# Two phases for sequence 1's stacks, maxima split on GpSimd between pieces of ternary work, v's row means at step 4

## The chip, the cores and the metric

The kernel runs on all 8 cores of one Trainium2 chip. Each core works on two of the 16 sequences and none talks to another. The metric is the device time of the slowest core in microseconds (us), a median over runs.

## The reference

Two pre-norm transformer layers on x (16 x 256 x 128, fp32), 16 heads of 8 features:

```python
x = x + attn0(layernorm(x))      # softmax(q k^T * 8**-0.5) v, then Wp
x = x + ffn0(layernorm(x))       # linear plus pooled low-rank part
x = x + attn1(layernorm(x))      # linear attention with elu + 1
x = x + ffn1(layernorm(x))       # relu^2 between two ternary ("bitlinear") matrices
# bitlinear: scale = mean |w| per row; tern = clip(round(w / scale), -1, 1)
# ffn1's hidden layer adds gate * (x v^T fast_b^T u^T)
```

What matters here is attn0. Its q and k are kept at more than bf16 precision by splitting each value into three bf16 parts, high (part 0), middle (part 1) and low (part 2), and multiplying six pairs of parts; and it subtracts the row maximum inside the score product.

## The kernel before, in words

**Stacks.** For sequence n, `q_stack[n]` and `k_stack[n]` hold, in each half of the 128 partitions, six groups of eight rows (8 features): each group has one part of q and one part of k, as `Q_SLOTS` and `K_SLOTS` say, so one bf16 product over 48 rows sums all six pairs of parts. Four more rows carry the negated row maxima, as two bf16 parts each, in q_stack and ones in k_stack.

Sequence 0's stacks are made on the core by TensorE products with 0/1 matrices (`spread`) and copies on ScalarE. **Sequence 1's go through DRAM.** SyncE's queue (SP) writes the parts to `qk_parts` in `write_parts` (line 374, six DMAs, rows of 512 bytes; a part stands in DRAM once for every group that uses it, 768 KB in all) and reads them back as stacks (lines 392 and 393, four DMAs of 48 rows of 4 KB, 192 KB each). TensorE waits for all four at head 16.

**The loop.** `plan()` writes out one order for all engines. Steps s = 0 to 31 each take head m = s for the maxima: two products into a ring of three PSUM banks (line 1009, TensorE), then `tensor_reduce` on VectorE (line 746). Head e = s - 13 follows with scores (line 1021, TensorE) and exp (line 611, ScalarE). The score product of e = 0 stands in step 13, after m = 13's first product. Heads are handled in groups of four. For group g the maxima are rounded to bf16 (`round_max`, line 755), the rest is taken (`rest_max`, line 760), TensorE turns both (`send_max`, line 1045, at step 4g + 7), ScalarE copies them (line 547) and SP sends 4 KB to four partitions of q_stack (line 399), before e = 4g at step 4g + 13. Between the heads, TensorE also takes the products of probabilities and v (line 1061).

**Beside the loop** (`BESIDE`, `PREP`): GpSimd (POOL) prepares the ternary weights as one stretch from step 18: `scales` (lines 444 to 448) waits for `abs_sum` from VectorE (lines 737 and 739), then ten compares of 128 or 512 columns (lines 456 and 457) and two subtractions (line 460). The row means of `v` (line 728 on VectorE, 465 and 467 on POOL) stand at step 11, and TensorE's `lowrank` (line 970) at step 12 waits for them. After the loop comes sequence 1's tail, a chain through all later layers. Each engine executes its own instructions strictly in order.

Of the kernel before, what the change touches and what calls it, by code (L numbers as in the profile page):

```python
# [49 lines left out]
Q_SLOTS = [slice(0, 5, 2), slice(1, 4, 2), slice(5, 6)]  # L50
K_SLOTS = [slice(3, 6), slice(1, 3), slice(0, 1)]
# [9 lines left out]
SEND_AFTER = (1, 2, 4)  # L61
# [28 lines left out]
BESIDE = [("high", 1), ("spread_k", 1), ("spread_q", 1), ("middle", 1), ("spread_odd", 1), ("pooled", 0), ("x_bp", 0), ("v", 0),  # L90
          ("spread_k", 2), ("spread_q", 2), ("spread_odd", 2), ("spread_k", 3), ("spread_q", 3), ("spread_odd", 3), ("stack", 1),
          ("centre", 0), ("lowrank", 0), ("scales", 0)]
# [7 lines left out]
def plan():  # L100

    last = N * H
    steps = [(None, None, [(name, n)]) for name, n in
             [("warm_up", 0), ("consts", 0), ("make_spread", 0), ("stats", 0), ("apply", 0), ("fill", 2), ("turned", 0), ("stats", 1), ("make_spread", 1),
              ("qk", 0), ("apply", 1), ("fill", 2), ("high", 0), ("middle", 0), ("turned", 1), ("spread_first", 0), ("make_spread", 2), ("qk", 1)]]
# [24 lines left out]


def two_layer_kernel(nc, x, xT, w1, w2, w3, w4, ident_in, face_max, spread_in, out):
    ctx = ExitStack()
    with ctx:
# [12 lines left out]
        parts_dram = nc.dram_tensor("qk_parts", (2, GROUPS, P, S), BF16, kind="Internal").ap()  # L150
# [122 lines left out]
        parts_out, stack_in = sem("parts_out"), sem("stack_in")  # L273
# [28 lines left out]
        PART_WRITES = 2 * 3  # L302
        STACK_READS = 4
# [47 lines left out]
        def _(sp):  # L351
# [16 lines left out]
            def write_parts(part):  # L368

                for a, slots in enumerate((Q_SLOTS, K_SLOTS)):  # L370
                    sp.wait_ge((part_hi, part_mid, part_lo)[part], 2 + a + 1)
                    dst = parts_dram[a, slots[part]].rearrange("g p s -> p g s")
                    src = parts[1][:, a, part:part + 1, :].broadcast_to(dst.shape)
                    sp.dma_start(dst, src).then_inc(parts_out, 16)
# [10 lines left out]
            def stack(_):  # L385

                sp.wait_ge(parts_out, 16 * PART_WRITES)
                src = parts_dram.rearrange("a g (d h j) s -> a h (g d) j s", h=2, j=PAIRS)
# [16 lines left out]
            run_plan(stages={"high": high_part, "middle": lower_parts, "stack": stack, "send_max": send_max, "out": store})  # L405
# [3 lines left out]
        def _(pool):  # L409
# [31 lines left out]
            def scales():  # L441
# [8 lines left out]
            def ternary():  # L450

                pool.wait_ge(half_done, 2)
                for c in range(HC + 1):
                    m, cols = (0, tile_of(c)) if c < HC else (1, slice(0, HID))
                    src = w3_sb[:, m * HID:(m + 1) * HID][:, cols]
                    pool.tensor_scalar(tern_pos[:, m, cols], src, half_scale[:, c:c + 1], row_scale[:, c:c + 1], ALU.is_gt, ALU.mult).then_inc(tern_signs, 1)  # L456
                    pool.tensor_scalar(tern_neg[:, m, cols], src, neg_half[:, c:c + 1], row_scale[:, c:c + 1], ALU.is_lt, ALU.mult).then_inc(tern_signs, 1)  # L457
                for m in range(2):
                    pool.wait_ge(tern_signs, 2 * (HC + m))
                    pool.tensor_tensor(tern[:, m, :], tern_pos[:, m, :], tern_neg[:, m, :], ALU.subtract).then_inc(tern_done, 1)  # L460
# [8 lines left out]
            def fc_means(_):  # L469
# [4 lines left out]
                pool.wait_ge(tern_done, 1)  # L474
# [41 lines left out]
            def ternary_weights(_):  # L516
                scales()
                ternary()

            run_plan(stages={"stats": inv_std("a0"), "apply": apply, "middle": low_part, "make_spread": make_spread, "pooled": pooled, "x_bp": x_plus_bp,  # L520
                             "lowrank_means": lowrank_means, "fc_means": fc_means,
                             "scales": ternary_weights, "x1": inv_std("f0"), "x2turn": x2turn})
# [126 lines left out]
        def _(dve):  # L649
# [46 lines left out]
            def high_part(n):  # L696
# [33 lines left out]
            def fc_means(_):  # L730
                dve.wait_ge(tern_done, 1)
# [16 lines left out]

            def group_max(g):
                return neg_max[:, g, :, :].rearrange("p t (j h) -> p t j h", h=2)  # L750

            def round_max(g):

                dve.wait_ge(max_done, (g + 1) * GROUP)
                nc.vector.tensor_copy(neg_max_parts[:, g, :, :, :, 0], group_max(g)).then_inc(max_hi, 1)

            def rest_max(g):

                dve.wait_ge(max_hi, g + 1)
                nc.vector.tensor_tensor(neg_max_parts[:, g, :, :, :, 1], group_max(g), neg_max_parts[:, g, :, :, :, 0], ALU.subtract).then_inc(max_lo, 1)  # L760
# [125 lines left out]
        def _(pe):  # L886
# [97 lines left out]
            def proj_turn(half):  # L984
                pe.wait_ge(tern_done, 2)
# [255 lines left out]
```

## Time and profile before

| | us |
|---|---|
| median of 3 runs (lowest, highest) | 85.88 (85.64, 89.05) |
| the profiled execution | 85.89 |
| its span, slowest core (all cores) | 84.3 (82.2 to 84.3) |
| PE, DVE, ACT, POOL busy | 72.9, 60.1, 45.7, 34.8 |

The span runs from the first to the last instruction of a core; 1.6 us of the profiled time lie around it. The profile's engines are PE (TensorE products), PEld (its weight loads), DVE (VectorE), ACT (ScalarE), POOL (GpSimd) and SPq (SyncE's queue). An instruction's row gives its start, its time, its line and, in brackets, how long its engine was idle before it and what ended that.

### The profile page before, as it was taken

How to read it: one execution, taken by the hardware profiler on the slowest of the kernel's cores; microseconds unless marked ns; L12 is line 12 of the kernel's file. 1: busy time of each engine (PE TensorE's matmuls, PEld its weight loads, DVE VectorE, ACT ScalarE, POOL GpSimd, SP SyncE). 2: the span in 40 equal slices, each digit the busy share in tenths (PEclk: the TensorE clock that was granted, in tenths of full speed). 3: DMA queues.
4: the chain of work that ended last, by engine and by line, in shares of the span. 5: the costliest groups of instructions: out<-in, count | busy, mean ns of one | idle time of the engine just before them, and what ended most of it. 6: DMA issues, size and time to landing. Idle time of an engine off the chain costs nothing.

```text
span 84.3 us, 2054 instructions; the slowest of 8 cores (82.2 to 84.3 us)
## 1 busy us (share of the span) xinstructions
PE 72.9 (86%) x531; PEld 46.2 (55%) x531; DVE 60.1 (71%) x188; ACT 45.7 (54%) x100; POOL 34.8 (41%) x56
## 2 busy tenths in 40 slices
PE   2997899986938999999988999999994997889970
PEld 1333477755715555554434465438772774867950
DVE  3858878999872779978877067467549989837650
ACT  0745559965853786577773958943350435220700
POOL 5963249996030001899999605820003340000000
PEclk9999999999997599999999999999999999888888
DMA  0987994642287000000000000000000000001001
GB/s 2 241 155 175 224 269 170 190 128 69 45 218 119 0 2 8 2 4 2 2 0 10 0 2 4 0 8 0 0 0 0 0 0 4 4 8 62 0 0 62
DMA packets 3451, 4.61 MB, mean 55 GB/s; under 512 B 376, under 2 KB 2712, under 8 KB 3432
## 3 DMA queue, kind: packets, MB, share of 16 engines
q1 hardware_dynamic: 3008, 3.95, 17.9%
q10 hardware_dynamic: 432, 0.53, 3.5%
q8 instruction: 5, 0.08, 0.5%
q14 instruction: 6, 0.05, 0.2%
HBM read 3.40 MB, written 1.05 MB: 53 GB/s over the span
## 4 chain that ended last, share of the span: by engine, by line
PE 69%; DVE 12%; issue 7%; DMA 3%; POOL 3%; ACT 1%; DVEq 0%; POOLq 0%; ACTq 0%
PE pv_bank L1061 11%; PE max_bank L1009 10%; PE score_bank L1021 10%; PE turn_max_bank L1045 3%; DMA x_sb<-x 3%; PE score_bank L940 3%; PE max_bank L888 3%; PE max_bank L1166 3%; PE max_bank L1111 2%; POOL rstd_a L431 2%; PE score_bank L1158 2%; PE pv_bank L888 1%; PE score_bank L931 1%; PE score_bank L1166 1%; DVE neg_max L746 1%
## 5 line engine op out<-in xcount | busy, mean ns | idle before, releaser
L746 DVE TENSOR_REDUCE neg_max<-max_bank 128x2 f32<-128x512 f32 x32 | 21.4, 687 | 4.8 <-PE max_bank L1009 4.6
L611 ACT ACTIVATE probs<-score_bank 128x512 f32<-128x512 f32 x32 | 18.1, 593 | 7.6 <-PE score_bank L1021 7.5
L1009 PE MATMUL max_bank<-k_stack,q_stack 128*128 128x256 bf16 x64 | 15.0, 289 | 0.3 <-DVE neg_max L746 0.3
L1021 PE MATMUL score_bank<-q_stack,k_stack 128*128 128x256 bf16 x64 | 14.7, 288 | 0.1
L1061 PE MATMUL pv_bank<-probs,v_hat 128*32 128x256 f32 x128 | 10.0, 390 | 0.2 <-issue 0.2
L1009 PEld LDWEIGHTS max_bank<-k_stack,q_stack 128*128 128x128 bf16 x64 | 6.1, 101 | 5.7 <-issue 3.8
L1069 PE MATMUL max_bank<-blank 128*128 128x512 bf16 x17 | 6.2, 522 | 1.6 <-DVE blank L651 1.6
L1021 PEld LDWEIGHTS score_bank<-q_stack,k_stack 128*128 128x128 bf16 x64 | 6.1, 103 | 2.6 <-issue 1.7
L431 POOL TENSOR_TENSOR rstd_f<-var_eps_f,half_pow 128x2 f32<-128x2 f32 x2 | 1.4, 712 | 12.4 <-DVE var_eps_f L671 12.4
L506 POOL TENSOR_SCALAR spread<-spread_base 128x768 bf16<-128x768 bf16 x2 | 4.4, 2202 | 2.8 <-DVE parts L708 2.8
L456 POOL TENSOR_SCALAR tern_pos<-w_sb,half_scale,row_scale 128x128 f32<-128x128 f32 (+1 forms) x5 | 5.3, 1054 | 0.2 <-POOL neg_half L448 0.2
L457 POOL TENSOR_SCALAR tern_neg<-w_sb,neg_half,row_scale 128x128 f32<-128x128 f32 (+1 forms) x5 | 5.3, 1063 | 0.0
L547 ACT ACTIVATE neg_maxT<-turn_max_bank 4x512 bf16<-4x512 bf16 x8 | 4.6, 574 | 0.7 <-PE turn_max_bank L1045 0.7
L1061 PEld LDWEIGHTS pv_bank<-probs,v_hat 128*32 128x32 f32 x128 | 2.6, 108 | 3.9 <-issue 3.7
L940 PE MATMUL score_bank<-parts,spread 128*128 128x256 bf16 x36 | 4.7, 272 | 0.0
L1069 PEld LDWEIGHTS max_bank<-blank 128*128 128x128 bf16 x17 | 2.1, 128 | 4.5 <-issue 4.4
L431 POOL TENSOR_TENSOR rstd_a<-var_eps_a,half_pow 128x2 f32<-128x2 f32 x4 | 2.9, 718 | 3.6 <-DVE var_eps_a L671 3.6
L575 ACT ACTIVATE k_stack<-score_bank 48x512 bf16<-48x512 f32 x6 | 3.5, 590 | 1.1 <-PE score_bank L940 1.0
L858 DVE TENSOR_TENSOR hid<-hid 128x256 f32<-128x256 f32 x8 | 3.3, 418 | 1.0 <-ACT hid L639 0.8
L625 ACT ACTIVATE kq_exp<-kq,minus_one 128x256 f32<-128x256 f32 x4 | 2.0, 509 | 3.5 <-DVE kq L813 3.4
L1045 PE MATMUL turn_max_bank<-ident_bf,neg_max_parts 128*4 128x128 bf16 x32 | 3.3, 228 | 0.7 <-DVE neg_max_parts L760 0.7
L940 PEld LDWEIGHTS score_bank<-parts,spread 128*128 128x128 bf16 x36 | 3.3, 97 | 0.8 <-issue 0.3
(230 smaller groups left out, 151.3 us busy)
## 6 DMA issues: line engine op xcount, KB each, us to landing
w_sb<-w SPq DMA_DIRECT2D x1, 904.0 KB, 7.8
w_sb<-w SPq DMA_DIRECT2D x1, 512.0 KB, 8.9
qk_parts<-parts SPq DMA_DIRECT2D x2, 192.0 KB, 2.8
k_stack<-qk_parts SPq DMA_DIRECT2D x2, 192.0 KB, 4.3
q_stack<-qk_parts SPq DMA_DIRECT2D x2, 192.0 KB, 4.6
w_sb<-w ACTq DMA_DIRECT2D x1, 258.0 KB, 5.2
x_sb<-x SPq DMA_DIRECT2D x2, 128.0 KB, 3.0
xT_sb<-xT SPq DMA_DIRECT2D x1, 256.0 KB, 9.1
```

Source lines behind the costliest of these rows:

```text
L431: pool.tensor_tensor(rstd[t][n][:, :], var_eps[t][n][:, :], half_pow[:, :], ALU.pow).then_inc(ln_rstd[t], 1)
L456: pool.tensor_scalar(tern_pos[:, m, cols], src, half_scale[:, c:c + 1], row_scale[:, c:c + 1], ALU.is_gt, ALU.mult).then_inc(tern_signs, 1)
L457: pool.tensor_scalar(tern_neg[:, m, cols], src, neg_half[:, c:c + 1], row_scale[:, c:c + 1], ALU.is_lt, ALU.mult).then_inc(tern_signs, 1)
L547: nc.scalar.activation(dst, src, ACT.Copy).then_inc(signal, 1)
L611: nc.scalar.activation(probs[:, e % PROBS_RING, :], score_bank[e % RING][:, :], ACT.Exp, scale=SCALE).then_inc(exp_done, 1)
L746: nc.vector.tensor_reduce(neg_max[:, m // GROUP, :, m % GROUP], max_bank[m % RING][:, :].rearrange("p (t s) -> p t s", t=TT), AX.X, ALU.ma ...
L940: ins = nc.tensor.matmul(spread_bank[c][a][:, tile_of(i, S)], spread[:, c * CHUNK + i, a, part, :], parts[0][:, a, part, :], start=(part = ...
L1009: return nc.tensor.matmul(out_cols, q_stack[n][:, j, tile_of(t)], k_stack[n][:, half, j, :], start=True, stop=True)
L1021: return nc.tensor.matmul(score_bank[e % RING][:, tile_of(t, S)], k_stack[n][:, half, j, tile_of(t)], q_stack[n][:, j, :], start=True, sto ...
L1045: ins = nc.tensor.transpose(bank[0:4, tile_of(TT * j + t)], neg_max_parts[:, g, t, j].rearrange("p h a -> p (h a)"), ident_bf[:, :])
L1061: ins = nc.tensor.matmul(pv_bank[32 * c:32 * c + 32, b * S:(b + 1) * S], v_hat[n][:, t, a, 4 * b + c, :], probs[:, (g * GROUP + c) % PROBS ...
L1069: nc.tensor.matmul(prep_bank[0][:, :], blank[:, 0:P], blank[:, :], start=True, stop=True)
```

## The change

Three things. (a) `IN_DRAM`: `qk_parts` holds each of sequence 1's parts fewer times: q's copies are 2, 2 and 1, k's 1, 1 and 1 (512 KB instead of 768). The order of the six groups in a stack is new, with the four groups of high and middle parts first. The stacks are read in two phases: `upper_stack` (four DMAs, groups 0 to 3, once the high and middle parts are in DRAM), placed ahead of group 0's `send_max` on SP, and `low_stack` (four DMAs, groups 4 and 5) behind it. k's upper groups are read with a source that repeats (`broadcast_to([2, 2, ...])`), q's low groups with a source that takes DRAM copies 0 and 4 (`[0:5:4]`). (b) `round_max` and `rest_max` move from VectorE to GpSimd, both one step after a group's last head. The ternary work is cut into sixteen pieces, one for each of steps 18 to 33, and group g's rounding stands at step 4g + 4 among them. (c) v's row means move from step 11 to step 4; `x_bp` from step 2 to 14; the second use of the high parts on VectorE becomes a stage `rest` of its own, in the same place.

```diff
-Q_SLOTS = [slice(0, 5, 2), slice(1, 4, 2), slice(5, 6)]
-K_SLOTS = [slice(3, 6), slice(1, 3), slice(0, 1)]
+Q_SLOTS = [(0, 1, 4), (2, 3), (5,)]
+K_SLOTS = [(0, 2, 5), (1, 3), (4,)]
+IN_DRAM = [(slice(0, 2), slice(2, 4), slice(4, 5)), (slice(1, 2), slice(2, 3), slice(0, 1))]
-SEND_AFTER = (1, 2, 4)
+SEND_AFTER = (1, 1, 4)
-          ("spread_k", 2), ("spread_q", 2), ("spread_odd", 2), ("spread_k", 3), ("spread_q", 3), ("spread_odd", 3), ("stack", 1),
-          ("centre", 0), ("lowrank", 0), ("scales", 0)]
-BESIDE_AT = (0, 1, 1, 1, 1, 2, 2, 3, 4, 5, 5, 8, 9, 9, 9, 10, 12, 18)
+          ("spread_k", 2), ("spread_q", 2), ("spread_odd", 2), ("upper_stack", 1), ("spread_k", 3), ("spread_q", 3), ("spread_odd", 3), ("low_stack", 1),
+          ("centre", 0), ("lowrank", 0), ("x_bp", 0), ("scales", 0)] + [("tern", i) for i in range(16)]
+BESIDE_AT = (0, 1, 1, 1, 1, 1, 2, 3, 4, 5, 5, 6, 6, 8, 8, 8, 10, 12, 14, 18) + tuple(range(18, 34))
-PREP_AT = (11, 38.0, 45.5, 49.0, 51.0, 52.0)
+PREP_AT = (4, 38.0, 45.5, 49.0, 51.0, 52.0)
-        parts_dram = nc.dram_tensor("qk_parts", (2, GROUPS, P, S), BF16, kind="Internal").ap()
+        parts_dram = nc.dram_tensor("qk_parts", (2, 5, P, S), BF16, kind="Internal").ap()
-                for half in range(2):
-                    rows = slice(half * HALF, half * HALF + ROWS)
-                    sp.dma_start(k_stack[1][rows, half], src[1, half]).then_inc(stack_in, 16)
-                    sp.dma_start(q_stack[1][rows], src[0, half]).then_inc(stack_in, 16)
+            def in_dram(a, half):
+                return parts_dram[a].rearrange("c (d h j) s -> h c d (j s)", h=2, j=PAIRS)[half]
+            def upper_stack(_):
+                sp.wait_ge(upper_out, 16 * 4)
+                sp.wait_ge(set_by_pool, POOL_SETS)
+                for half in range(2):
+                    rows = stack_rows(half, 0, 4)
+                    k_src = in_dram(1, half)[1:3].unsqueeze(0).broadcast_to([2, 2, DK, PAIRS * S])
+                    sp.dma_start(k_stack[1][rows, half].rearrange("p j s -> p (j s)"), k_src).then_inc(stack_in, 16)
+                    sp.dma_start(q_stack[1][rows].rearrange("p j s -> p (j s)"), in_dram(0, half)[0:4]).then_inc(stack_in, 16)
+            def low_stack(_):
+                sp.wait_ge(low_out, 16 * 2)
+                for half in range(2):
+                    rows = stack_rows(half, 4, 2)
+                    sp.dma_start(k_stack[1][rows, half].rearrange("p j s -> p (j s)"), in_dram(1, half)[0:2]).then_inc(stack_in, 16)
+                    sp.dma_start(q_stack[1][rows].rearrange("p j s -> p (j s)"), in_dram(0, half)[0:5:4]).then_inc(stack_in, 16)
-            def ternary():
...
+            def ternary(i):
+                m, c = i // 8, i % 8 // 2
+                cols = tile_of(c) if m == 0 else half_of(i % 4 // 2)
+                rows = c if m == 0 else HC
+                if i == 0:
+                    pool.wait_ge(half_done, 2)
...
+            def round_max(g):
+                pool.wait_ge(max_done, (g + 1) * GROUP)
+                pool.tensor_copy(neg_max_parts[:, g, :, :, :, 0], group_max(g)).then_inc(max_hi, 1)
+            def rest_max(g):
+                pool.wait_ge(max_hi, g + 1)
+                pool.tensor_tensor(neg_max_parts[:, g, :, :, :, 1], group_max(g), neg_max_parts[:, g, :, :, :, 0], ALU.subtract).then_inc(max_lo, 1)
```

Pieces 0 to 7 are compares of 128 columns, 8 to 11 compares of 256, 12 to 15 subtractions of 256.

## Rows read from the trace of the kernel before

**Rows 1.** The slowest core's span and its mean granted TensorE clock:
```profile
core 4: 84.3 us, clock 0.950
```

**Rows 2.** The page's part 4: what the chain that ended last consists of:
```profile
PE 69%; DVE 12%; issue 7%; DMA 3%; POOL 3%; ACT 1%; DVEq 0%; POOLq 0%; ACTq 0%
```

**Rows 3.** Timeline, PE, core 4: start, us, engine, line, what, [idle before <-releaser]:
```profile
25.53 0.37 PE L970 MATMUL pv_bank<-v_centred,w_sb 16*16 16x128 f32 x2 [1.65 <-POOL v_centred L467]
26.31 0.42 PE L1009 MATMUL max_bank<-k_stack,q_stack 128*128 128x256 bf16 x1
...
29.10 0.39 PE L1009 MATMUL max_bank<-k_stack,q_stack 128*128 128x256 bf16 x1
```

**Rows 4.** The same timeline on core 6, head 16's first product:
```profile
28.52 0.27 PE L1009 MATMUL max_bank<-k_stack,q_stack 128*128 128x256 bf16 x1 [0.54 <-DMA q_stack<-qk_parts]
```

**Rows 5.** Timeline of SP's queue, core 4 (start, time of issuing): writes four, five, all six; reads:
```profile
16.40 0.70 SPq L374 DMA_DIRECT2D qk_parts<-parts  x1
17.19 2.08 SPq L374 DMA_DIRECT2D qk_parts<-parts  x1
14.33 5.42 SPq L374 DMA_DIRECT2D qk_parts<-parts  x6
...
21.67 0.33 SPq L392 DMA_DIRECT2D k_stack<-qk_parts  x1
...
22.98 0.42 SPq L393 DMA_DIRECT2D q_stack<-qk_parts  x1
```

**Rows 6.** DMA view: KB and us to landing of the fourth and sixth write, the last read:
```profile
qk_parts<-parts SPq DMA_DIRECT2D x1, 128.0 KB, 3.9
qk_parts<-parts SPq DMA_DIRECT2D x1, 64.0 KB, 1.6
q_stack<-qk_parts SPq DMA_DIRECT2D x1, 192.0 KB, 5.2
```

**Rows 7.** Stages: us, busy and (count) of PE, PEld, DVE, ACT, POOL, PEclk, DMA share, GB/s:
```profile
24.00:26.00 2.00, 0.47 (x3) 0.21 (x3) 0.90 (x4) 0.34 (x2) 0.83 (x2) 1.00 1.02 225
```

**Rows 8.** DMA view of 34.0 to 35.5 us: one transfer to four partitions:
```profile
DMA packets 8, 0.00 MB, mean 3 GB/s; under 512 B 4, under 2 KB 8, under 8 KB 8
```

**Rows 9.** DMA view of 82 to 84 us (40 slices), one transfer from 128 partitions:
```profile
GB/s 0 0 0 0 0 0 0 0 0 0 0 0 0 0 0 0 0 0 0 20 246 287 369 369 328 328 328 246 82 21 0 0 0 0 0 0 0 0 0 0
DMA packets 144, 0.13 MB, mean 66 GB/s; under 512 B 16, under 2 KB 144, under 8 KB 144
```

**Rows 10.** Timeline of POOL, core 4:
```profile
18.63 1.70 POOL L483 TENSOR_TENSOR x_bp<-x_sb,w_sb 128x128 f32<-128x128 f32 x4
...
34.30 0.27 POOL L448 TENSOR_SCALAR neg_half<-row_scale 128x5 f32<-128x5 f32 x1
34.75 0.81 POOL L456 TENSOR_SCALAR tern_pos<-w_sb,half_scale,row_scale 128x128 f32<-128x128 f32 x1 [0.18 <-POOL neg_half L448]
...
41.05 2.08 POOL L456 TENSOR_SCALAR tern_pos<-w_sb,half_scale,row_scale 128x512 f32<-128x512 f32 x1
...
45.15 2.50 POOL L460 TENSOR_TENSOR tern<-tern_pos,tern_neg 128x512 f32<-128x512 f32 x2
...
51.25 0.72 POOL L431 TENSOR_TENSOR rstd_f<-var_eps_f,half_pow 128x2 f32<-128x2 f32 x1 [3.59 <-DVE var_eps_f L671]
```

**Rows 11.** Timeline of PE, core 4: the turns of groups 4, 5, 6 and 7:
```profile
35.67 0.39 PE L1045 MATMUL turn_max_bank<-ident_bf,neg_max_parts 128*4 128x128 bf16 x4
...
39.19 0.39 PE L1045 MATMUL turn_max_bank<-ident_bf,neg_max_parts 128*4 128x128 bf16 x4
...
42.71 0.39 PE L1045 MATMUL turn_max_bank<-ident_bf,neg_max_parts 128*4 128x128 bf16 x4
...
47.09 0.39 PE L1045 MATMUL turn_max_bank<-ident_bf,neg_max_parts 128*4 128x128 bf16 x4
```

**Rows 12.** Timeline of DVE, core 4: a rounding, and the last sum for the scales:
```profile
30.59 0.16 DVE L755 CAST neg_max_parts<-neg_max 128x8 bf16<-128x8 f32 x1
...
32.53 0.68 DVE L739 TENSOR_REDUCE abs_sum<-w_sb 128x1 f32<-128x512 f32 x1
```

More of the change, by code:

```diff
@@ L85 @@
 PV_AFTER = (2, 4)
[L90 to L93 removed]
+BESIDE = [("high", 1), ("rest", 1), ("spread_k", 1), ("spread_q", 1), ("middle", 1), ("spread_odd", 1), ("pooled", 0), ("v", 0),
+          ("spread_k", 2), ("spread_q", 2), ("spread_odd", 2), ("upper_stack", 1), ("spread_k", 3), ("spread_q", 3), ("spread_odd", 3), ("low_stack", 1),
+          ("centre", 0), ("lowrank", 0), ("x_bp", 0), ("scales", 0)] + [("tern", i) for i in range(16)]
+BESIDE_AT = (0, 1, 1, 1, 1, 1, 2, 3, 4, 5, 5, 6, 6, 8, 8, 8, 10, 12, 14, 18) + tuple(range(18, 34))
 PREP = [("lowrank_means", 0), ("fc_means", 0), ("fc_raw", 0), ("fc_raw", 1), ("proj_turn", 0), ("proj_turn", 1)]
[L95 removed]
+PREP_AT = (4, 38.0, 45.5, 49.0, 51.0, 52.0)
 TAIL0_AT = (31.5, 32.5, 33.5, 34, 36, 39, 41, 43, 44, 45, 47.5, 50.5, 53.5, 53.5, 55.5, 56.5, 57.5,
@@ L368, in write_parts @@
             def write_parts(part):
-                for a, slots in enumerate((Q_SLOTS, K_SLOTS)):
+                for a in range(2):
                     sp.wait_ge((part_hi, part_mid, part_lo)[part], 2 + a + 1)
-                    dst = parts_dram[a, slots[part]].rearrange("g p s -> p g s")
+                    dst = parts_dram[a, IN_DRAM[a][part]].rearrange("c p s -> p c s")
                     src = parts[1][:, a, part:part + 1, :].broadcast_to(dst.shape)
-                    sp.dma_start(dst, src).then_inc(parts_out, 16)
+                    sp.dma_start(dst, src).then_inc(low_out if part == 2 else upper_out, 16)
             def high_part(n):
@@ L403, in store @@
                 sp.dma_start(out[n], x4[n][:, :, :]).then_inc(out_done, 16)
-            run_plan(stages={"high": high_part, "middle": lower_parts, "stack": stack, "send_max": send_max, "out": store})
+            run_plan(stages={"high": high_part, "middle": lower_parts, "upper_stack": upper_stack, "low_stack": low_stack, "send_max": send_max, "out": store})
             sp.wait_ge(out_done, 16 * N)
@@ L439, in pooled, with scales @@
                 pool.tensor_scalar(w2c("bk1", 2 * P), w2c("bk1", 2 * P), 1.0, None, ALU.add).then_inc(bias_one_done, 1)
-            def scales():
+            def scales(_):
                 pool.wait_ge(abs_done, 2)
@@ L448, in scales @@
                 pool.tensor_scalar(neg_half[:, :], row_scale[:, :], -0.5, None, ALU.mult).then_inc(half_done, 1)
-            def ternary():
[L452 to L460, printed above, removed]
+            def ternary(i):
+                m, c = i // 8, i % 8 // 2
+                cols = tile_of(c) if m == 0 else half_of(i % 4 // 2)
+                rows = c if m == 0 else HC
+                src = w3_sb[:, m * HID:(m + 1) * HID][:, cols]
+                if i == 0:
+                    pool.wait_ge(half_done, 2)
+                if m == 0 or i < 12:
+                    if i % 2 == 0:
+                        pool.tensor_scalar(tern_pos[:, m, cols], src, half_scale[:, rows:rows + 1], row_scale[:, rows:rows + 1], ALU.is_gt, ALU.mult).then_inc(tern_signs, 1)
+                    else:
+                        pool.tensor_scalar(tern_neg[:, m, cols], src, neg_half[:, rows:rows + 1], row_scale[:, rows:rows + 1], ALU.is_lt, ALU.mult).then_inc(tern_signs, 1)
+                else:
+                    m, cols = (i - 12) // 2, half_of(i % 2)
+                    pool.wait_ge(tern_signs, 8 + 4 * m)
+                    pool.tensor_tensor(tern[:, m, cols], tern_pos[:, m, cols], tern_neg[:, m, cols], ALU.subtract).then_inc(tern_done, 1)
             def lowrank_means(_):
@@ L514, in low_part, with group_max @@
                         pool.tensor_tensor(parts[n][:, a, 2, :], rest[n][:, a, :], parts[n][:, a, 1, :], ALU.subtract).then_inc(part_lo, 1)
[L516 to L520, printed above, removed]
+            def group_max(g):
+                return neg_max[:, g, :, :].rearrange("p t (j h) -> p t j h", h=2)
+            def round_max(g):
[4 more added lines that the diff above has]
+                pool.tensor_tensor(neg_max_parts[:, g, :, :, :, 1], group_max(g), neg_max_parts[:, g, :, :, :, 0], ALU.subtract).then_inc(max_lo, 1)
+            run_plan(stages={"round_max": round_max, "rest_max": rest_max, "stats": inv_std("a0"), "apply": apply, "middle": low_part, "make_spread": make_spread, "pooled": pooled, "x_bp": x_plus_bp,
                              "lowrank_means": lowrank_means, "fc_means": fc_means,
-                             "scales": ternary_weights, "x1": inv_std("f0"), "x2turn": x2turn})
+                             "scales": scales, "tern": ternary, "x1": inv_std("f0"), "x2turn": x2turn})
         @block.scalar
@@ L1205 @@
         for part in range(3):
-            for g in range(GROUPS)[slots[part]]:
+            for g in slots[part]:
                 base[place, side, part, place // PAIRS % 2 * HALF + g * DK + place // H] = 1.0
```

32 lines of the change are left out of this document (11 added, 21 removed).

## The prediction

> **What bounds the kernel now.** I read the spans and clocks first, then the chain that ended last, then PE's timeline around head 16, SP's queue, and last POOL's timeline against PE's turns. The slowest core, core 4, takes 84.3 us with a mean clock of 0.950 [rows 1]; the profiled execution's 85.89 us are that and 1.6 us around it. It is also within 0.01 of the runs' median of 85.88, so a sum made against this execution is one against the median. 69% of the chain is PE's own work [rows 2]: what delays PE's ordered stream in the loop delays the end.
>
> Two things disturb that stream before head 16. `lowrank` waits 1.65 us for v's centred rows [rows 3]. And head 16's first product waits for sequence 1's stacks: on core 6 it starts at 28.52, after 0.54 us of waiting for the read of q_stack, three heads after the first stall [rows 4]. On core 4 the products at 26.31 take 0.42 us where the same form takes 0.27 on core 6 at 28.52: after the idle time PE ran at the lower of its two clock levels (1.2 instead of 2.4 GHz), and head 16 came at 29.10 [rows 3, 4]. So the v stall stands in the shadow of the stacks: removing it alone would make head 16 wait for the stacks instead.
>
> From 35.67 to 42.71 the turns of groups 4, 5 and 6 are 3.52 us apart [rows 11]. In this stretch PE is full; DVE's and POOL's work lies beside it. DVE's roundings (0.16 us by their row, twice a group [rows 12]) are beside it too, so taking them off DVE gains nothing there. I allow 0.1 us for it before head 16, where DVE and PE take turns.
>
> **Part 1, v's row means at step 4: 1.65 us of stall away.** POOL is free of `pooled` at 18.63, where x_bp now starts [rows 10], x_bp having been moved; DVE's sum and two small POOL operations then end some 2 us later, well ahead of PE's `lowrank` at about 23.9. Head 13's first product can start at 24.2. What comes next is late instead: the scores of head 0, which need group 0's maxima, and head 16, which needs the stacks. x_bp at step 14 costs nothing: POOL is empty then, and its 1.70 us are read only by the tail.
>
> **Part 2, the writes.** The fourth write was issued at 16.40 and landed 3.9 us later, at 20.3; the fifth held SP for 2.08 us, the sixth was issued by 14.33 + 5.42 = 19.75 [rows 5, 6]. upper_stack waits for the fourth write, now of 64 KB instead of 128, and stands behind the sixth on SP. The sixth landed 1.6 us after its issue with 64 KB. I let the upper reads start at 19.75. Bounds: 18.1 if the 2.08 us shrink to the 0.4 of an ordinary issue, 20.3 if the fourth write lands as now.
>
> **Part 3, the reads, the first disputed cost.** The old last read landed at 22.98 + 5.2 = 28.18, that is 6.5 us after the first read's issue at 21.67 [rows 5, 6]. 768 KB at the 225 GB/s of the stage with all engines busy (share 1.02) are 3.4 us [rows 7], which leaves at most 3.1 us fixed; the sixth write says at most 1.6 [rows 6]. I take 2.0.
>
> How many of the 16 DMA engines carry a read? A transfer from 128 partitions shows 144 packets, of them 16 under 512 bytes: 128 rows and 16 small ones, one for each engine's completion [rows 9]. The transfer of group maxima, whose slowest dimension has 4 elements, shows 8 packets, 4 of them small: 4 rows, 4 completions, so 4 engines [rows 8]. A transfer's engines thus follow the size of its slowest dimension. In the change, k's upper reads repeat the source: their slowest source dimension is the repetition, of size 2. q's low reads step from copy 0 to copy 4: size 2 again. The rest (q upper, k low) steps through DRAM without a gap, as 32 and 16 rows, and can use 16. By this pattern the four reads of size 2 run on two engines each, and if each takes the first engines, as the pattern leaves open, on the same two. No read of size 2 is in the trace; bounds are 2 engines and 16.
>
> One of the two engines then moves rows of 4 KB: k upper 16 + 16, q upper 2 + 2, together 36 before the maxima of group 0; then k low 1 + 1 and q low 8 + 8, together 54. Price of a row: 225 GB/s over 16 engines are 14.1 GB/s each, 0.29 us a row, in a stage loaded on all engines [rows 7]; the store's best slices, 369 GB/s, are 23 GB/s each, 0.175 us a row [rows 9]. With two engines at work the second is nearer. Stacks: 19.75 + 2.0 + 54 x 0.175 = 31.2, and 0.3 to PE (28.18 to 28.52 above): head 16 at 31.5 instead of 29.10, **+2.4 us**. Bounds: +0.8 (start at 18.1) and, at 0.29 us a row, 37.7, +8.6.
>
> The maxima of group 0 queue behind the upper reads on SP and on the same engines: 19.75 + 2.0 + 36 x 0.175 + 0.3 = 28.4. PE stands from 24.2 until then. Heads 13 to 15 took 29.10 - 26.31 = 2.8 us with PE at the lower clock [rows 3], so they end at 31.2, just inside the wait for the stacks. Both waits are one term.
>
> The Trainium skill ("DMA: Bandwidth & Descriptors", the rules for kernel authors) speaks against this change: it says that a leading zero-stride broadcast of c copies confines a whole DMA to at most c engines, and elsewhere in that page ("Why a DMA increments its semaphore by 16 and not by 1") that the lowest-numbered engines are taken. By that rule the term is the +2.4; by an even spread over sixteen it would be a gain of the same size (first rival). The trace agrees as far as it goes, with 4 engines for 4 rows.
>
> **Part 4, rounding between ternary pieces, the second.** POOL is in order. Group 4's rounding (step 20) now stands behind the scales and pieces 0 and 1, and PE's turn of group 4 (step 23) waits for it. The scales were ready at 34.30 + 0.27 = 34.57, after DVE's sum that started at 32.53 [rows 10, 12]. A compare of 128 columns takes 0.80 (34.75 to 35.55 by its row), of 512 2.08, so of 256 by a straight line 1.22; a subtraction of 512 took 1.25, of 256 between 0.62 and 1.25, I take 0.70 [rows 10]. Rounding and rest are two small operations with a wait between: 0.27 + 0.18 + 0.27 = 0.72 [rows 10]; the dearest small row is 0.72 each, which would make 1.6. With 0.1 us to PE:
>
> - group 4: 34.57 + 0.18 + 2 x 0.80 + 0.72 + 0.1 = 37.2; PE's turn was at 35.67: 1.5 us late
> - group 5: 4 x 0.80 + 0.72 = 3.92 more, 41.1 against 39.19: 1.9
> - group 6: 2 x 0.80 + 2 x 1.22 + 0.72 = 4.76 more, 45.85 against 42.71: 3.1
> - group 7: 2 x 1.22 + 2 x 0.70 + 0.72 = 4.56 more, 50.4 against 47.09: 3.3 [rows 11]
>
> POOL needs 3.9 to 4.8 us for what PE passes in 3.52: it becomes the bound of the loop. DVE reaches the sums for the scales up to 0.2 us earlier, relative to head 16, without its own roundings. **+3.1 us**, which the later chain has no slack to absorb, since it is PE's own (69%). Bounds: 1.5, if the pieces of later groups go faster beside a waiting PE, and 5 with the dear small operations. Both terms count from head 16, so they add: the scales' sums stand at step 18 of DVE and move with it. A lower clock after these new idle stretches makes PE later where POOL has already made it late, so I charge nothing for it.
>
> **Sum.** 85.9 + 2.4 + 3.1 - 0.1 = **91.3 us**.
>
> **Rivals.**
> - *The reads spread over 16 engines.* Upper reads start at 19.75, the last low read is issued nine issues later at about 23.6, lands near 26.3 and head 16 comes at 26.7: -2.4. The turns still cost 3.1: **86.6 us**. For it: the old reads had share 1.02 [rows 7]. Against: rows 8. 0.15.
> - *Faster: the front gain is kept.* With spread reads the kernel gets to head 16 at 26.7 and the turns are late by under 0.7 us, the point from which it ends below 84.16: **83.5 us**. Group 4 alone would need its 2.6 us between scales and turn to fit into 35.67 - 34.57 = 1.1. 0.04.
> - *Few engines, but POOL in time* (its pieces overlap with waits I count twice): 85.9 + 2.4 = **88.3 us**. 0.08.
> - *Few engines at the loaded price*, 0.29 us a row: 85.9 + 8.6 + 3.1 = **97.6 us**. For it: eight cores read at once. 0.08.
>
> **Numbers.** The forecast has 0.65. About 2% is what a measurement of this kernel can tell from no change, 84.2 to 87.6 us. Faster 0.04; within 2% 0.12, most of the first rival; slower 0.84. The likeliest case's own range is 89.0 to 94.5 (the start of the reads, the small operations). For 8 in 10 the range reaches down to the first rival, 86.5, and up to 95.5; outside are the fast case and the loaded price.
>
> **What would show it.** Reads of k's upper groups whose DMA share is far below 1 while they run; PE idle from 24.2 to about 28 and head 16 waiting for q_stack or k_stack at about 31.5; PE idle ahead of L1045 for groups 4 and 6 with POOL as releaser, 1.5 and 1.2 us; no wait of L970. Wrong would be: share near 1 and head 16 before 28 (part 3 fails), or turns 3.52 us apart again (part 4 fails).

## The result, and the profile after

The changed kernel takes 93.3 us (median of 4 runs, 93.13 to 94.02) against 85.89 us for the kernel before, measured beside it: a ratio of 1.084, 95% interval 1.074 to 1.095. It is slower. Some executions of any kernel here are some per cent longer, with a lower granted clock on some cores; the ratios in this document leave them out and so can differ from the quotient of two medians. Spans and clocks of the profiled execution, which took 93.13 us; the slowest core before had 84.3 us at 0.950 [rows 1]:

```profile
core 2: 90.6 us, clock 0.943
...
core 7: 91.6 us, clock 0.925
```

The chain that ended last (core 7's), first by engine, then its dearest parts:

```profile
PE 42%; DMA 18%; POOL 11%; issue 9%; DVE 8%; ACT 4%; SPq 4%; ACTq 1%; DVEq 1%; POOLq 0%
DMA q_stack<-neg_maxT 7%; DMA w_sb<-w 7%; PE score_bank L1037 7%; PE pv_bank L1077 5%; POOL tern_pos L474 5%; POOL tern_neg L476 4%; DMA qk_parts<-parts 4%; PE max_bank L1025 3%; PE max_bank L904 2%; PE max_bank L1182 2%; SPq L399 2%; PE ma
```

Before, PE's own work was 69% of it, DMA 3% and POOL 3% [rows 2]. Both new shares have their place in PE's timeline on core 2 (L986 is `lowrank`, L1037 the scores, L1061 a group's turn, L1025 a maximum product):

```profile
22.93 0.37 PE L986 MATMUL pv_bank<-v_centred,w_sb 16*16 16x128 f32 x2
...
29.53 0.37 PE L1037 MATMUL score_bank<-q_stack,k_stack 128*128 128x256 bf16 x1 [5.99 <-DMA q_stack<-neg_maxT]
...
29.91 0.42 PE L1037 MATMUL score_bank<-q_stack,k_stack 128*128 128x256 bf16 x1
...
32.48 0.40 PE L1025 MATMUL max_bank<-k_stack,q_stack 128*128 128x256 bf16 x1
...
35.92 0.38 PE L1061 MATMUL turn_max_bank<-ident_bf,neg_max_parts 128*4 128x128 bf16 x4
...
40.52 0.38 PE L1061 MATMUL turn_max_bank<-ident_bf,neg_max_parts 128*4 128x128 bf16 x4 [1.00 <-POOL neg_max_parts L547]
...
48.61 0.38 PE L1061 MATMUL turn_max_bank<-ident_bf,neg_max_parts 128*4 128x128 bf16 x4 [0.89 <-POOL neg_max_parts L547]
```

`lowrank` no longer waits (1.65 us before [rows 3]). Instead PE stands for 5.99 us (5.80 to 7.37 over the cores) before head 0's scores, because group 0's maxima have not arrived. After that its products take 0.42 us, at the lower clock level. Head 16 (32.48) has no wait of its own on this core. In the loop the turns of groups 4 and 6 wait for POOL.

The slowest core's 7.3 us over the 84.3 of before, cut at the turns of groups 3 and 7. Group 3's turn in the kernel before, core 4, from PE's timeline:

```profile
32.15 0.39 PE L1045 MATMUL turn_max_bank<-ident_bf,neg_max_parts 128*4 128x128 bf16 x4
```

| | before, core 4 | after, core 2 | after, core 7 |
|---|---|---|---|
| turn of group 3 | 32.15 | 35.92 (+3.8) | 36.96 (+4.8) |
| from there to group 7's turn | 14.94 | 17.05 (+2.1) | 16.99 (+2.1) |
| from there to the end | 37.2 | 37.6 (+0.4) | 37.6 (+0.4) |
| span | 84.3 | 90.6 | 91.6 |

So two thirds of the loss arise before group 3, and nearly all the rest is POOL's. SP's queue on core 2 shows the order in which the reads and the maxima (L413) were issued:

```profile
14.31 4.82 SPq L374 DMA_DIRECT2D qk_parts<-parts  x6
19.83 0.72 SPq L398 DMA_DIRECT2D k_stack<-qk_parts  x1
20.61 0.40 SPq L399 DMA_DIRECT2D q_stack<-qk_parts  x1
21.04 1.22 SPq L398 DMA_DIRECT2D k_stack<-qk_parts  x1
22.31 0.41 SPq L399 DMA_DIRECT2D q_stack<-qk_parts  x1
22.83 0.66 SPq L413 DMA_DIRECT2D q_stack<-neg_maxT  x1
```

And the stages of core 2 (us, busy time and count of PE, PEld, DVE, ACT and POOL, PEclk, DMA share, GB/s), then the DMA view of 28 to 30 us:

```profile
24.00:26.00 2.00, 0.00 (x0) 0.00 (x0) 0.00 (x0) 0.00 (x0) 1.32 (x4) 1.00 0.53 93
26.00:28.00 2.00, 0.00 (x0) 0.00 (x0) 0.00 (x0) 0.00 (x0) 0.00 (x0) 0.89 0.26 65
28.00:30.00 2.00, 0.47 (x3) 0.38 (x4) 0.00 (x0) 0.00 (x0) 0.00 (x0) 0.50 0.13 52
30.00:32.00 2.00, 2.00 (x11) 1.12 (x10) 1.46 (x3) 1.19 (x2) 0.00 (x0) 0.50 0.09 36
```

```profile
DMA packets 36, 0.10 MB, mean 52 GB/s; under 512 B 9, under 2 KB 11, under 8 KB 36
```

A share of 0.13 is two engines of sixteen, and 52 GB/s are 26 GB/s for each: 4,096 bytes take 0.157 us. From 26 us until the maxima have come, every compute engine is idle. POOL around group 4's rounding:

```profile
39.06 0.81 POOL L476 TENSOR_SCALAR tern_neg<-w_sb,neg_half,row_scale 128x128 f32<-128x128 f32 x1
39.82 0.19 POOL L542 CAST neg_max_parts<-neg_max 128x8 bf16<-128x8 f32 x1
40.16 0.21 POOL L547 TENSOR_TENSOR neg_max_parts<-neg_max,neg_max_parts 128x8 bf16<-128x8 f32 x1 [0.15 <-POOL neg_max_parts L542]
40.35 0.80 POOL L474 TENSOR_SCALAR tern_pos<-w_sb,half_scale,row_scale 128x128 f32<-128x128 f32 x1
```

POOL is in order and has no gap beyond the 0.15 us between rounding and rest, and PE's turn (40.52) follows the end of the rest at 40.37.

### The profile page after: what moved, and what is told of

It reads as the page before. It is cut to its first block, busy times and chain, and to the rows that moved or that the text cites. A ratio compares the mean times of both kernels' runs of the same rounds, so it can differ in the third digit from the quotient of the medians.

```text
span 91.6 us, 2065 instructions; the slowest of 8 cores (88.1 to 91.6 us)
## 1 busy us (share of the span) xinstructions
PE 73.7 (81%) x531; PEld 46.5 (51%) x531; DVE 58.7 (64%) x172; ACT 46.2 (50%) x100; POOL 38.6 (42%) x76
## 4 chain that ended last, share of the span: by engine, by line
PE 42%; DMA 18%; POOL 11%; issue 9%; DVE 8%; ACT 4%; SPq 4%; ACTq 1%; DVEq 1%; POOLq 0%
DMA q_stack<-neg_maxT 7%; DMA w_sb<-w 7%; PE score_bank L1037 7%; PE pv_bank L1077 5%; POOL tern_pos L474 5%; POOL tern_neg L476 4%; DMA qk_parts<-parts 4%; PE max_bank L1025 3%; PE max_bank L904 2%; PE max_bank L1182 2%; SPq L399 2%; PE max_bank L1127 2%; SPq L398 1%; PE score_bank L1127 1%; PE turn_max_bank L1061 1%
## 5 line engine op out<-in xcount | busy, mean ns | idle before, releaser
L1037 PE MATMUL score_bank<-q_stack,k_stack 128*128 128x256 bf16 x64 | 15.7, 299 | 6.2 <-DMA q_stack<-neg_maxT 6.2
L1025 PE MATMUL max_bank<-k_stack,q_stack 128*128 128x256 bf16 x64 | 15.7, 299 | 0.0
L1037 PEld LDWEIGHTS score_bank<-q_stack,k_stack 128*128 128x128 bf16 x64 | 6.3, 106 | 9.0 <-issue 7.8
L1025 PEld LDWEIGHTS max_bank<-k_stack,q_stack 128*128 128x128 bf16 x64 | 6.4, 105 | 5.3 <-issue 3.3
L542 POOL CAST neg_max_parts<-neg_max 128x8 bf16<-128x8 f32 x8 | 1.5, 193 | 10.1 <-DVE neg_max L775 10.1
L1061 PE MATMUL turn_max_bank<-ident_bf,neg_max_parts 128*4 128x128 bf16 x32 | 3.3, 228 | 2.0 <-POOL neg_max_parts L547 1.8
L1061 PEld LDWEIGHTS turn_max_bank<-ident_bf,neg_max_parts 128*4 128x4 bf16 x32 | 1.8, 85 | 4.1 <-issue 4.1
```

Of the source, the lines that this page charges most:

```text
L1025: return nc.tensor.matmul(out_cols, q_stack[n][:, j, tile_of(t)], k_stack[n][:, half, j, :], start=True, stop=True)
L1037: return nc.tensor.matmul(score_bank[e % RING][:, tile_of(t, S)], k_stack[n][:, half, j, tile_of(t)], q_stack[n][:, j, :], start=True, sto ...
L1061: ins = nc.tensor.transpose(bank[0:4, tile_of(TT * j + t)], neg_max_parts[:, g, t, j].rearrange("p h a -> p (h a)"), ident_bf[:, :])
```

## The experiments

Times of the kernel before spread between 85.4 and 92.3 us on the chips used here, since the slowest of eight cores sets each; single cores with a span of 86 to 91 us come in some executions and not in others. The table therefore has the median over the eight cores' spans beside the time: first of the profiled execution, then the median of this over all executions. The kernel before has 84.2 in its profiled execution and 83.1 to 83.6 in the executions measured beside these kernels; the changed kernel has 90.8 and 90.1.

| kernel | median us (runs) | median span, profiled | median span, all |
|---|---|---|---|
| changed, all reads on many engines | 89.88 (4) | 86.4 | 85.6 |
| changed, rounding on VectorE | 90.40 (4) | 87.2 | 87.2 |
| changed, both | 88.05 (11) | 83.9 | 83.9 |
| changed, only k's reads spread | 89.97 (5) | 87.0 | 87.2 |
| changed, group 0's maxima from ScalarE's queue | 93.09 (1) | 90.6 | 90.6 |
| before, v's row means at step 4 | 90.12 (4) | 84.1 | 84.0 |
| before, pieces and rounding on GpSimd | 89.92 (4) | 87.3 | 87.5 |
| before, pieces alone | 86.06 (10) | 83.6 | 83.2 |
| both undone, and the maxima from ScalarE's queue | 88.38 (4) | 83.5 | 83.5 |
| the same, subtractions set apart | 86.56 (6) | 84.0 | 83.1 |
| before, pieces, subtractions set apart | 85.70 (4) | 83.2 | 83.2 |

**Spread reads.** Each read whose slowest dimension has two elements becomes two reads:

```diff
-                    k_src = in_dram(1, half)[1:3].unsqueeze(0).broadcast_to([2, 2, DK, PAIRS * S])
-                    sp.dma_start(k_stack[1][rows, half]..., k_src)
+                    for copy in range(2):
+                        sp.dma_start(k_stack[1][stack_rows(half, 2 * copy, 2), half]..., in_dram(1, half)[1:3])
...
-                    sp.dma_start(q_stack[1][rows]..., in_dram(0, half)[0:5:4])
+                    for i, c in enumerate((0, 4)):
+                        sp.dma_start(q_stack[1][stack_rows(half, 4 + i, 1)]..., in_dram(0, half)[c:c + 1])
```

> The changed kernel, with each read whose slowest source dimension has size 2 cut in two: k's upper groups as two reads of 16 rows, q's low groups as two of 8 rows; twelve reads instead of eight, the same bytes. Theory (few engines carry such a read): no read runs on two engines, head 16 comes near 27.3 us on core 4 instead of 32.5 or later, the scores of head 0 no longer wait 6 us for group 0's maxima, and the turns of groups 4 to 7 are then late by about 3 us against POOL: 86.5 to 87.5 us. Rival (the two phases themselves, eight small reads and maxima queued behind them, are slow on any engines): head 0's scores still wait over 4 us, 91 us or more, since four more issues of 0.45 us each stand on SP.

The stage that had a share of 0.53 with 93 GB/s in the changed kernel, on core 2:

```profile
24.00:26.00 2.00, 0.00 (x0) 0.00 (x0) 0.00 (x0) 0.00 (x0) 1.33 (x4) 0.75 0.49 121
```

Head 0 now waits 1.3 to 3.3 us instead of 5.8 to 7.4, and POOL is still late: 0.9 to 1.1 us at group 4 on six cores, 0.9 at group 6 on all. Its cores' median falls by 4.4 us, to 2.2 over before (by 4.5, to 2.0 over, with all executions). The time itself, 89.88, misses the 86.5 to 87.5 expected: the maxima still stand behind four, now six, reads, and the slowest cores pass heads 13 to 15 at the lower clock.

**Rounding back on VectorE**, the two stages in `block.vector` again, all else as changed:

> The changed kernel with the rounding of the maxima back on VectorE, at one and two steps after a group's last head as before; ternary pieces and reads stay as changed. Theory (POOL holds PE's turns, in the changed kernel for 1.0 us at group 4 and 0.9 us at group 6 on core 2): these waits go, nothing replaces them, 91.0 to 91.5 us. Rival (the turns' waits are slack, the late reads carry all of the loss): 93 us, as the changed kernel.

Turns of groups 3 to 6 on core 0, no wait before any of them:

```profile
36.65 0.38 PE L1061 MATMUL turn_max_bank<-ident_bf,neg_max_parts 128*4 128x128 bf16 x4
...
40.17 0.39 PE L1061 MATMUL turn_max_bank<-ident_bf,neg_max_parts 128*4 128x128 bf16 x4
...
43.69 0.39 PE L1061 MATMUL turn_max_bank<-ident_bf,neg_max_parts 128*4 128x128 bf16 x4
...
47.21 0.39 PE L1061 MATMUL turn_max_bank<-ident_bf,neg_max_parts 128*4 128x128 bf16 x4
```

They are 3.52 us apart as in [rows 11], while head 0's wait (6.74 on this core) stays. The reads alone thus cost 3.0 us of median span by the profiled executions and 3.6 by all of them. The time of 90.40 us is under the 91.0 to 91.5 expected.

**Both edits:**

> Both edits together: reads cut so that none has a slowest dimension of size 2, rounding back on VectorE. Theory: both causes are gone, head 16 near 27.3 us and turns 3.52 us apart: 83.5 to 84.5 us, under the kernel before. Rival (a third cost, such as the lower clock level after the change of DMA traffic, or the eight or twelve reads): 86 us or more.

The cores' median comes back to 83.9, against 84.2 in the profile of the kernel before and 83.6 over the executions measured beside it; the ratio is 1.002 (0.990 to 1.014), no difference that this could tell. So the two terms are the whole loss, within 1.4%. What is left of the change here, its third part, the smaller writes and some `spread` stages a step or two earlier, neither gains nor costs more than that. The gain that was expected beyond it (83.5 to 84.5 us) is not there: the median of 88.05 is no better than the 87.60 of the kernel before beside it, 7 of the 11 executions had a core over 86 us, and head 0 still waits 1.55 to 2.9 us for the maxima, which PE passes partly at the lower clock.

**Only k's upper reads spread**, q's low reads left as changed:

> The changed kernel with only k's upper reads cut into two of 16 rows each; q's low reads keep their slowest dimension of 2, that is 16 rows on each of two engines instead of 48. Theory (rows on the busiest engine set the wait): head 0's scores wait about as in a_spread, 1.3 to 3.3 us instead of 6; head 16 comes about 1 us later than there, near 29.5 us, since the low reads end 16 x 0.16 us after they begin; between a_spread and the changed kernel, 89.5 to 91 us. Rival (it is the number of size-2 reads in flight, not their rows): head 0 still waits 4 us or more.

On core 4 two waits follow each other:

```profile
26.04 0.27 PE L1037 MATMUL score_bank<-q_stack,k_stack 128*128 128x256 bf16 x1 [1.36 <-DMA q_stack<-neg_maxT]
...
30.88 0.27 PE L1025 MATMUL max_bank<-k_stack,q_stack 128*128 128x256 bf16 x1 [3.11 <-DMA q_stack<-qk_parts]
```

Over the cores head 0 waits 0.6 to 3.2 us and head 16 1.0 to 3.1, to start at 28.9 to 30.9 (29.5 was expected). With all reads spread, head 16 waited at most 0.8. k's upper reads set head 0, q's low reads set head 16. Each kind of read on two engines has its own stall.

**Group 0's maxima from ScalarE's queue.** ScalarE sends them right after it has copied them, and SP leaves group 0 out; the reads are as changed:

```diff
             def send_max(g):
                 copy(neg_maxT[:, g, :], turn_max_bank[0:4, 0:S].bitcast(BF16), max_turned, g + 1, maxT_done)
+                if g == 0:
+                    act.wait_ge(maxT_done, 1)
+                    act.dma_start(q_stack[0][MAX_ROWS, 0:GROUP // 2, :], neg_maxT[:, 0, :]).then_inc(max_rows_in[0], 16)
```

> The changed kernel with only group 0's maxima sent from ScalarE's DMA queue, past the stack reads on SP's. Theory 'the 6 us wait of head 0 is the maxima waiting behind the stack reads on SP's two busiest engines': if packets of the two queues take turns on an engine, the wait of head 0 falls below 2 us and head 16 then waits for the stack's last rows, which land at about 31.5: head 16 at 31.7 to 32.5, time 91 to 93. If the maxima still queue behind the rows on the engine itself, head 0 still waits 5 to 6 us. Rival 'the wait is for something else than the reads': no change in head 0's wait.

PE on core 6:

```profile
26.59 0.37 PE L1042 MATMUL score_bank<-q_stack,k_stack 128*128 128x256 bf16 x1 [2.09 <-DMA q_stack<-neg_maxT]
...
32.36 0.27 PE L1030 MATMUL max_bank<-k_stack,q_stack 128*128 128x256 bf16 x1 [2.82 <-DMA q_stack<-qk_parts]
```

The maxima arrive some 3 us sooner, so they had been queued behind the reads of their own queue. Head 0's wait of 2.0 to 2.6 us is just over the 2 expected and far from the 5 to 6 of waiting on the engine itself. The time of the one execution is 93.09, as before the edit: head 16 waits for the last rows of the stacks, up to 4.84 us, and starts at 32.3 to 33.4. The 5.99 us before head 0 in the changed kernel stood in front of a second stall of the same cause.

**v's row means at step 4**, in the kernel before:

```diff
-PREP_AT = (11, 38.0, 45.5, 49.0, 51.0, 52.0)
+PREP_AT = (4, 38.0, 45.5, 49.0, 51.0, 52.0)
```

> The kernel before with v's row means at step 4 instead of 11, nothing else. Theory (the 1.65 us stall stands in the shadow of the stacks): no wait of lowrank, but head 16 waits for the read of q_stack or k_stack about as long more: 85.5 to 86.2 us. Rival (the stall is on the path): 84.2 us.

The time was expected at 85.5 to 86.2 us. All four executions took 89.0 to 90.8, a ratio of 1.035 (1.024 to 1.047). The early part went as expected: the wait of `lowrank` falls from 1.65 to 0.24 us, and head 16 then waits 2.0 to 2.3 us for q_stack, to start at 28.6 to 29.4: the stall in the shadow of the stacks, as read in [rows 3, 4]. The cores' median is hardly changed (84.1). But core 1 took 87.5 us, and its time was lost 17 us later. DVE, then POOL, on core 1:

```profile
45.12 2.47 DVE L755 CAST neg_max_parts<-neg_max 128x8 bf16<-128x8 f32 x1
```

```profile
45.08 2.48 POOL L460 TENSOR_TENSOR tern<-tern_pos,tern_neg 128x512 f32<-128x512 f32 x2
```

The rounding costs 0.16 us elsewhere [rows 12]. Here it takes 2.47, ends when POOL's two subtractions end, and PE waits 2.82 us for `yT_raw` behind it (0.7 on the other cores), after which its clock is at the lower level from 48 to 50 us. On cores 3 and 4 the rest's subtraction took 2.21 and 2.30 us in the same place; their clock stayed at the higher level and they ended at 84.9. So here the held operation made a core long only where the lower clock came on top. The kernel before has the same operations on both engines, hardly apart. Its core 0, DVE and then POOL:

```profile
44.94 0.16 DVE L760 TENSOR_TENSOR neg_max_parts<-neg_max,neg_max_parts 128x8 bf16<-128x8 f32 x1
```

```profile
45.17 2.50 POOL L460 TENSOR_TENSOR tern<-tern_pos,tern_neg 128x512 f32<-128x512 f32 x2
```

The last small operation ends 0.07 us before the subtractions start, and 0.05 to 0.20 us before them on all eight cores.

**Pieces and rounding on GpSimd, in the kernel before:**

> The kernel before with the second part of the change alone: rounding on GpSimd one step after a group, ternary work in sixteen pieces; stacks and v's row means as before. Theory (POOL bounds the loop): PE waits for POOL ahead of the turns of group 4 (1.2 to 1.5 us), perhaps 5, and 6 (about 0.9 us), 88.0 to 89.0 us on an execution whose kernel before takes 85.9. Rival (the waits of the changed kernel come from its late front and have slack here): the turns stay 3.52 us apart, 86 us.

All eight cores show the same two waits, 1.07 to 1.09 us at group 4 and 0.89 to 0.90 at group 6, and the ratio is 1.045 (1.040 to 1.050), 3.9 us; the 89.92 us are above the 88.0 to 89.0 expected. That is more than the 2.1 us of the changed kernel because group 0's rounding here stands behind `x_bp` on POOL, which the change moves to step 14. PE on core 4, the turn of group 0:

```profile
20.97 0.38 PE L1047 MATMUL turn_max_bank<-ident_bf,neg_max_parts 128*4 128x128 bf16 x4 [1.96 <-POOL neg_max_parts L533]
```

Before it waited 0.65 for DVE and stood at 19.68, 1.3 us earlier. On cores 1, 3, 6 and 7 PE then went on at the lower clock (six products of `spread` took 1.49 us on core 1, 0.82 on core 4) and reached `lowrank` at 28.5 instead of 26.8, another 1.7 us. In the changed kernel, with `x_bp` at step 14, group 0's turn stands at 19.31 on core 2. So that move, which I costed at nothing, is what keeps the 1.3 us from being paid; it was not run by itself.

**Pieces alone, rounding on VectorE, in the kernel before:**

> The kernel before with the ternary work cut into the sixteen pieces, rounding still on VectorE, nothing else changed. Theory (a small VectorE operation between two SBUF tiles that meets POOL's two-input subtraction is held until this ends: in d_vmeans it took 2.2 to 2.5 us beside 2.5 us of subtractions on three cores): with subtractions of 256 columns no rounding takes over 1.5 us, 85.4 to 86.5 us and fewer runs near 87.9. Rival (those long operations had another cause, such as instruction loading): they come again at over 2 us.

The ratio is 0.999 (0.995 to 1.002): cutting the ternary work costs and brings nothing. The four subtractions at the end run as one stretch of 2.80 us. In the profiled execution no rounding met them (none took over 0.5 us), so it says nothing on the held operation; 3 of the 10 executions still had a core over 86 us, against 8 of 14 for the kernel before.

**Both undone, and the maxima from ScalarE's queue**, the version meant to beat both kernels:

> c_both with one more edit: group 0's 4 KB of maxima go out from ScalarE's DMA queue, right behind ScalarE's copy, instead of from SP's behind the upper reads. Theory (in c_both the scores of head 0 waited 1.6 to 2.9 us for maxima that stood in SP's queue behind the upper reads, issue and bytes): the wait is under 0.6 us, head 16 waits for the stacks at about 27.7 us instead, 0.5 to 1 us less than c_both, spans 82 to 84 us on most cores. Rival (the wait is contention in the DMA engines, which both queues share): head 0's scores still start 1.5 us or more late.

Head 0's wait is gone; head 16's takes its place, 1.25 to 2.66 us, to start at 27.6 to 28.9. Six cores took 81.0 to 84.8 us, but cores 1 and 7 88.6 and 88.0. On core 1, DVE and then POOL:

```profile
45.64 2.73 DVE L782 TENSOR_TENSOR neg_max_parts<-neg_max,neg_max_parts 128x8 bf16<-128x8 f32 x1
```

```profile
45.57 2.77 POOL L483 TENSOR_TENSOR tern<-tern_pos,tern_neg 128x256 f32<-128x256 f32 x4
```

The same holds on cores 6 and 7 (2.65 and 2.58 us). On the three cores it starts 0.07 to 0.23 us after the first subtraction; on no other core does a 128x8 operation take over 0.6 us. PE then waits 1.5 to 1.7 us for `y`. On core 1 its clock falls to the lower level after that (PEclk 0.59 from 50 to 54 us, 1.00 on core 2), and on core 7 too (0.62). Core 6 kept 1.00 there and took 84.8 us. The version has a cost of its own besides: issuing the transfer keeps ScalarE's queue for 1.17 us on core 2, and `lowrank` waits 0.76 us on every core for ScalarE's `centred`.

**The same with the subtractions set apart by compares:**

```diff
-... + [("tern", i) for i in range(16)]
+... + [("tern", i) for i in (0, 1, 2, 3, 4, 5, 6, 7, 12, 8, 13, 9, 14, 10, 11, 15)]
...
-                    pool.wait_ge(tern_signs, 8 + 4 * m)
+                    pool.wait_ge(tern_signs, (8, 9, 10, 12)[i - 12])
```

> The kernel with spread reads, rounding on VectorE and group 0's maxima sent from ScalarE's queue, now with GpSimd's four 256-column subtractions set apart by single-input pieces (before: four in a row, 2.8 us). Theory 'a small VectorE operation cannot start or finish while GpSimd's two-input subtractions run': the 128x8 operations that took 2.58 to 2.73 us on cores 1, 6, 7 of the kernel with four in a row take at most about 0.9 us on every core (two subtractions of 0.70 us are still never adjacent), the cores at 88 us are gone, all spans 81 to 85, slowest core about 84.5, median 85.5 to 86.5. Rival 'these cores are slow for another cause (the clock)': single cores still take 87 to 89 us, with no VectorE operation over 1 us in them.

Core 1, DVE and then POOL:

```profile
45.08 0.26 DVE L777 CAST neg_max_parts<-neg_max 128x8 bf16<-128x8 f32 x1
...
46.30 0.59 DVE L782 TENSOR_TENSOR neg_max_parts<-neg_max,neg_max_parts 128x8 bf16<-128x8 f32 x1
```

```profile
44.76 1.22 POOL L479 TENSOR_SCALAR tern_neg<-w_sb,neg_half,row_scale 128x256 f32<-128x256 f32 x1
46.13 0.73 POOL L483 TENSOR_TENSOR tern<-tern_pos,tern_neg 128x256 f32<-128x256 f32 x1
```

The small operation meets one subtraction and ends with it (46.30 + 0.59 = 46.89; 46.13 + 0.73 = 46.86). The cast beside the compare takes 0.26. No 128x8 operation on any core takes over 0.6 us, and in its 6 executions none of 48 cores took over 86 us, against 4 of 32 with the four in a row. The median of 86.56 us is just over the 85.5 to 86.5 expected: spans reach 85.8, with head 16 still waiting 1.5 to 3.3 us for the stacks.

**The same order alone, in the kernel before:**

> The kernel before with the ternary work in pieces and the subtractions set apart. Theory of the held VectorE operation: spans of all cores 82.5 to 85, no 128x8 operation over 0.9 us on any core, median 85.5 to 86, and no execution near 88 or 89. Rival 'pieces in any order are worth nothing and the executions at 88 have another cause': same median, but 3 in 10 executions at 87.5 or more again.

The lowest median here: 85.45 to 85.91 us in four executions, none of 32 cores over 86 us, beside 85.58 to 89.31 for the kernel before (11 of 88 cores over 86). The ratio is 0.998 (0.988 to 1.007), so against the kernel before at its best it gains nothing. Taken with the kernel above, none of ten executions with the subtractions set apart had a core over 86 us, against 12 of 25 of the three kernels with four in a row and the rounding on VectorE (both edits; maxima from ScalarE's queue; pieces alone). That the held operation makes the long executions of the kernel before fits its distance of 0.05 to 0.20 us to the subtractions, but is argued: its profile shows no core of 87 us or more.

## Why the prediction was right, and the step that failed

The forecast was 91.3 us in a range of 86.5 to 95.5, slower with 0.84; measured were 93.3. The mechanism was right, both terms were off in size, and one of the steps between them failed.

- **v's stall goes, the next thing is late instead.** Shown in the changed kernel (no wait of L986) and alone (0.24 us left, head 16 waits 2.0 to 2.3).
- **The upper reads start at 19.75.** They started at 19.83.
- **Four reads run on the same two engines.** Share 0.13 with 52 GB/s. The Trainium skill's rule ("DMA: Bandwidth & Descriptors", the rules for kernel authors) that a leading zero-stride broadcast of c copies keeps a DMA to at most c engines agrees with the share of 0.13 here, where c is 2. Spreading the reads took 4.4 us off the cores' median.
- **0.175 us a row.** It was 0.157 once only two engines were left, from about 27 us on. By that price 36 rows before the maxima take 5.7 us, and 54 take 8.5. Earlier, at a share of 0.53 with 93 GB/s, a busy engine moved 11 GB/s, so the first rows may have been dearer.
- **The scores of head 0 at 28.4.** This is the term that was mis-sized: they came at 29.5 on core 2, 29.3 to 30.9 over the cores. The rows were cheaper by 0.65 us, so about 1.8 us more than allowed lie in what I gave 2.0 and 0.3 us (the time from the first issue to a steady stream and from the last packet to PE) or in dearer first rows. The issue of the second k read ended only at 21.04 + 1.22 = 22.26, which I had not counted. No run takes these apart.
- **Heads 13 to 15 end just inside the wait for the stacks, so both waits are one term.** This step failed. They ended at 32.48 on core 2, after 2.95 us at the lower clock, and head 16 had no wait: the stacks were in by then. Their last 4 KB moved at about 31.4 on this core, as forecast (31.2). The stall of head 0 set the front, and PE stayed at the lower clock beyond head 16, on core 7 until its products at 35.3 still took 0.42 us. The term was +3.8 to +4.8 by group 3's turn, against +2.4. That the late maxima alone don't make it is the result with the maxima sent from ScalarE's queue: the same time, by the stacks.
- **POOL becomes the bound of the loop.** It did, at the turns named (groups 4 and 6), but costs 2.1 us, not 3.1. A rounding and its rest took 39.82 to 40.37, 0.55 us, where I had 0.72; compares (0.80, 1.22) and subtractions (0.70) were as estimated. At group 4 the wait was 1.00 for 1.5: 0.17 us less are rounding and rest, and POOL started on the scales 0.99 us after group 3's turn (36.91 on core 2) instead of 1.21. Groups 5 and 7 had no wait.
- **x_bp at step 14 costs nothing.** True of its cost, but its old place would have cost 1.3 us with the rounding on POOL, as above.
- **No charge for the clock.** Wrong by part of the first term: PE was at the lower clock for 5 us after the stall. The 0.4 us behind group 7 may be the clock too, which fell in other places than before (granted 0.70 from 73 to 77 us on core 2, 0.81 from 71 us to the end on core 4 before); no run shows it.

The misses of +1.4 to +2.4 and -1.0 partly cancel, and 0.4 us come on top. The rival with spread reads (86.6) has its parts in the first experiment, where POOL's waits alone remain: it would have been 2.0 to 2.2 us over before by the cores' median, 1.3 to 1.5 us more than I gave it.

## What to carry to other kernels

Look at the slowest dimension of a DMA's source before you save bytes: a third fewer bytes in DRAM were paid for with reads on 2 engines of 16, and what stands behind them in the queue pays too. When work moves to an engine "with time to spare", count its order, not its share of busy time: POOL was busy for 34.8 of 84.3 us before, and with 0.55 us more for each group it was late at two of four turns. And when single cores are long in some executions, compare operation by operation the same line on a good and a bad core; here one instruction of 0.16 us took 2.7.

## What the runs showed of the hardware that I had not expected

- A VectorE operation of 128x8 elements in SBUF that met GpSimd's two-input subtractions ended only with them: 2.47 us beside two of 512 columns, 2.58 to 2.73 beside four of 256 back to back, 0.59 beside a single one, 0.16 alone. Beside compares, which read one tensor, it took up to 0.79. The Trainium skill ("SBUF — State Buffer", "Who interferes with whom") says that the two engines share a pair of ports as an exclusive lock for the whole instruction, for a VectorE instruction with two SBUF inputs or in a two-port mode. The trace agrees for one subtraction. Beside compares it does not: a rest with two SBUF inputs that started 0.07 us after a compare of 1.22 us took 0.51, in the changed kernel with rounding on VectorE, core 5. With four subtractions back to back the small operation got in between none of them. That is no rule for every row of such work: in the kernel before, on core 4, the rest of group 0 starts at 19.09 beside the four additions of `x_bp` that run from 18.63 to 20.33 [rows 10] and ends after 0.44 us, 0.80 us before the last of them. What makes the two cases differ stays open.
- After a wait of 6 us the products took 0.42 instead of 0.27 us for 5 us on core 7, so a wait costs the slow products behind it too. From head 0's first score to the next turn core 2 took 2.43 us (29.53 to 31.96), and 1.40 us (25.03 to 26.43) in the kernel with both edits, where a wait of 1.55 us had left the clock at its higher level: 1.0 us for the same work.
